# Weight casts of the attention stage issued in bundles at chunk ends, and a reread token tile transposed one product later

## The edit

Jobs count from 0, and the seven products of a job run in the order M4, M5, M1, M2, M3, M7, M6. The four blocks of tile 12 followed M3, M7 and M6 of job 19 and M4 of job 20; now they follow M7 and M6 of job 19 and M4 and M5 of job 20. Tile 13 stays where it was. In attention, tile t of the loop on GpSimd's queue issued the copy `xc` (t = 0, 1, 2) and two casts (t = 2 to 9) between the load of u for the next tile and the store of x1 of this one. Now eight casts follow the store of tile 2, six casts and one copy that of tile 6, two casts and two copies that of tile 10.

```diff
@@ blocks_after(j, m)
     if j == 19:
         if m <= M2:
             out += [(14 + m // 2, m % 2 * 2), (14 + m // 2, m % 2 * 2 + 1)]
-        else:
-            out.append((12, m - M3))
-    if j == 20 and m == M4:
-        out.append((12, 3))
-    elif j == 20 and m <= M3:
+        elif m >= M7:
+            out.append((12, m - M7))
+    if j == 20 and m <= M5:
+        out.append((12, 2 + m))
+    if j == 20 and M5 <= m <= M3:
         out.append((13, m - M5))
@@ GpSimd
+                UD_AT = {2: 8, 6: 6, 10: 2}
+                XC_AT = {6: (0,), 10: (1, 2)}
...
                         g.dma_start(out=u[(t + 1) % 2][:], in_=src
                                     ).then_inc(s_u[(t + 1) % 2].h, 16)
-                    if t < 3:
-                        g.dma_start(out=xc_hh[t], in_=x_h[(t + 13) * 128:(t + 14) * 128, :]
-                                    ).then_inc(s_xc.h, 16)
-                    for _i in range(2):
-                        if t >= 2 and nud < 32:
-                            cast_ud(nud)
-                            nud += 1
                     if t >= 1:
                         pow_x(t - 1)
                     store_x1(t)
+                    for _i in range(UD_AT.get(t, 0)):
+                        cast_ud(nud)
+                        nud += 1
+                    for i in XC_AT.get(t, ()):
+                        g.dma_start(out=xc_hh[i], in_=x_h[(i + 13) * 128:(i + 14) * 128, :]
+                                    ).then_inc(s_xc.h, 16)
```

## The computation

```python
def attn(x, Wqkv, bqkv, Wo, bo):             # x: (8, 2048, 4096)
    qkv = einsum('bsc,cf->bsf', x, Wqkv) + bqkv
    q, k, v = split(qkv)                     # each (8, 2048, 1024)
    a = softmax(q @ k.T / 32)
    return (a @ v) @ Wo + bo                 # back to 4096

def ffn(x, up, down, perm):                  # 16 blocks of 256 columns, hidden 1024
    t = x[:, perm].reshape(-1, 16, 256)
    t = gelu(einsum('bhd,hdm->bhm', t, up), approximate=False)
    t = einsum('bhm,hmd->bhd', t, down)
    return t.reshape(-1, 4096)[:, argsort(perm)]

x = x + layernorm(attn(layernorm(x)))
x = x + layernorm(ffn(layernorm(x)))
```

## The kernel as it stood

| | |
|---|---|
| timed runs | 1613.31, 1844.64, 1896.16 us |
| the profiled execution's own time | 1613.26 us |
| its span on the slowest core (4) | 1611.7 us |
| granted clock, mean of that core | 0.982 |
| PE busy | 1536.9 us (95%) |
| DVE / ACT / POOL busy | 857.0 (53%) / 653.1 (41%) / 205.6 us (13%) |
| chain that ended last | PE 84%, DMA 9%, DVE 3% |
| in the chain: `x_scr<-u`, `u<-x`, `xh<-h_scr` | 2%, 2%, 1% |

### Its profile

How to read it: one execution, slowest core, us unless ns; L and a number is a source line. 1 busy time by engine, 2 the same in 40 slices (tenths; PEclk the granted TensorE clock), 3 DMA queues, 4 the chain that set the end, 5 groups by cost and what they waited for, 6 DMA issues and landing times.

```text
span 1611.7 us, 32287 instructions; the slowest of 8 cores (1599.3 to 1611.7 us)
## 1 busy us (share of the span) xinstructions
PE 1536.9 (95%) x12246; PEld 1182.6 (73%) x12288; DVE 857.0 (53%) x1424; ACT 653.1 (41%) x820; POOL 205.6 (13%) x371
## 2 busy tenths in 40 slices
PE   2889999998999999999999999989999999999995
PEld 2778999887888888854444444434688888888884
DVE  6575666674634434331562633727546656655655
ACT  3331322114010111121452443524767777776775
POOL 4100101010101111010010111101001111211110
PEclk8989999999999999999999999999999999999997
DMA  9995798988698885699376994988976668767755
GB/s 140 165 166 88 122 147 156 174 142 147 116 161 117 132 131 92 124 190 171 79 130 114 182 159 82 199 181 253 308 246 173 185 190 173 211 188 197 182 128 212
DMA packets 156070, 260.10 MB, mean 161 GB/s; under 512 B 99760, under 2 KB 107952, under 8 KB 144304
## 3 DMA queue, kind: packets, MB, share of 16 engines
q0 software_dynamic: 42640, 175.13, 58.2%
q1 hardware_dynamic: 113280, 82.90, 20.9%
HBM read 284.21 MB, written 80.74 MB: 226 GB/s over the span
## 4 chain that ended last, share of the span: by engine, by line
PE 84%; DMA 9%; DVE 3%; issue 2%; ACT 1%; POOL 0%; DVEq 0%; POOLq 0%; ACTq 0%; SPq 0%
PE bank L813 31%; PE ps_f L974 14%; PE ps_m L960 14%; PE ps_p L906 9%; PE ps_p L891 7%; PE ps_s L861 6%; DMA xb<-x 4%; DMA x_scr<-u 2%; DMA u<-x 2%; PE ps_g L771 2%; PE ps_t L745 1%; DMA xh<-h_scr 1%; DMA fb<-wk 1%; DVE pb L1434 1%; DVE obl L1588 1%
## 5 line engine op out<-in xcount | busy, mean ns | idle before, releaser
L813 PE MATMUL bank<-A,fb 128*128 128x256 bf16 x2816 | 317.9, 273 | 1.5 <-DVE A L1238 1.5
L813 PEld LDWEIGHTS bank<-A,fb 128*128 128x128 bf16 x2816 | 275.7, 98 | 34.0 <-issue 1.7
L1155 ACT ACTIVATE midT<-ps_m 128x1024 bf16<-128x1024 f32 x256 | 248.0, 1020 | 117.0 <-PE ps_m L960 116.7
L960 PE MATMUL ps_m<-h2T,ud_sb 128*128 128x256 bf16 x2048 | 244.5, 273 | 0.5 <-ACT midT L1155 0.5
L974 PE MATMUL ps_f<-ud_sb,midT 128*128 128x256 bf16 x2048 | 244.3, 273 | 0.0
L813 PE MATMUL bank<-S,fb 128*128 128x256 bf16 x2112 | 242.3, 273 | 1.1 <-ACT sd L1031 1.1
L906 PE MATMUL ps_p<-wo_sb,oT 128*128 128x512 bf16 x1004 | 222.9, 380 | 6.7 <-DVE pb L1434 5.7
L813 PEld LDWEIGHTS bank<-S,fb 128*128 128x128 bf16 x2112 | 205.3, 98 | 24.6 <-issue 1.4
L960 PEld LDWEIGHTS ps_m<-h2T,ud_sb 128*128 128x128 bf16 x2048 | 200.1, 98 | 24.4 <-issue 0.8
L974 PEld LDWEIGHTS ps_f<-ud_sb,midT 128*128 128x128 bf16 x2048 | 200.3, 98 | 23.2
L906 PEld LDWEIGHTS ps_p<-wo_sb,oT 128*128 128x128 bf16 x1024 | 100.2, 98 | 127.4 <-issue 7.3
(11 more groups left out here) (108 smaller groups left out, 1420.2 us busy)
## 6 DMA issues: line engine op xcount, KB each, us to landing
out<-ob POOLq DMA_DIRECT2D x56, 512.0 KB, 4.3
fb<-wk POOLq DMA_DIRECT2D x32, 512.0 KB, 10.7
fb<-wv POOLq DMA_DIRECT2D x32, 512.0 KB, 9.0
x_scr<-u POOLq DMA_DIRECT2D x16, 1024.0 KB, 16.5
xf<-x_scr SPq DMA_DIRECT2D x16, 1024.0 KB, 6.8
ud_sb<-ud_scr SPq DMA_DIRECT2D x16, 1024.0 KB, 20.1
xq<-x_scr POOLq DMA_DIRECT2D x56, 256.0 KB, 5.7
u<-x POOLq DMA_DIRECT2D x13, 1024.0 KB, 13.8
```

The lines of the kernel that those rows point to most:

```text
L813: i = tn.matmul(to, b_form(s, m)[:, ct, :], a_form(un, m)[:, ct, :], start=(fresh and ct == 0), stop=(ct == 15), skip_group_check=not fresh)
L960: i = tn.matmul(ps_m[h][:, mi, :], up_sb[gi][:, kt, mt, :], h2T[:, 2 * gi + kt, :], start=(kt == 0), stop=(kt == 1))
L1155: s.activation(midT[gg % 2][:, 4 * h:4 * h + 4, :], ps_m[h][:], AF.Gelu).then_inc(s_gel.h, 1)
```

## Timing with the edit

New time over old: 1.0159, so slower.

The changed kernel took 1632.56 to 1642.53 us, against 1612.80 and 1613.31 us before: a ratio of 1.0159 with a 95% interval of 1.0100 to 1.0217. A gain of 7 us was forecast; it is a loss of some 25. In some executions of either kernel the cores of one die show a lower granted clock throughout and take longer; the times and ratios given here leave those out. The eight cores, within 13 us of each other before, now lie between 1606.1 and 1636.3 us in the profiled execution.

What follows compares the result with a forecast made beforehand. TensorE was taken to bound the kernel almost everywhere, so only its idle time in two places could come back: 1613.3 - 6 (attention) - 1.8 (reread tile) = about 1605.5 us. Predicted 1606 us, range 1599 to 1614.

Steps and rivals of the forecast that it cites:

- TensorE's stalls in attention come from DMA at its limit, and the bundles take them away: Attention, chunk end: DMA saturated (1.01) makes store and load of u long; with bundles about 6 of 6.7 us come back.
- The stretch at a chunk's end is free, and the feed-forward stage is untouched: Around av of the second chunk: DMA share 0.36, some 40 us to take a bundle; feed-forward stage unchanged.
- A bundle drains in 20 to 25 us: Attention, chunk boundary: a 4 MB bundle, at 5 us per MB, drains in 20 to 25 us, before the next load of u.
- The strongest danger is a bundle of 40 us that holds up a load of `u`, some 5 us at two of the three boundaries: Next chunk's first tile: slow bundle delays load of u, projections stall some 5 us at two boundaries; about 1621 us.
- The reread tile gains 1.8 us: Reread tile's transposes start one product (1.76 us) later; their 4.5 us wait shrinks to about 2.7, and the 1.8 stays.

## Review

### Why the prediction was wrong

The cause of the loss is one part of the change, the third bundle (two casts and two copies behind the store of tile 10). It is on GpSimd's DMA queue while SyncE's queue issues the first DMA transposes of the feed-forward stage, and the first four of these took 75.49 us instead of 10.65 on the slowest core. The load of `u` for tile 12, issued while both were in flight, took 42.11 us; the x1 sum waits for it, VectorE stops evicting, and TensorE waits 29.9 us in the projections where the same core waited 4.4 before. Put alone into the kernel before, this bundle gave a ratio of 1.0166 [1.0087, 1.0245]; the whole change gave 1.0159. With the third bundle away and no other transfer in the way of a transpose the ratio was 0.9989 [0.9933, 1.0046].

How the bundle does it is shown for the first part: while it drained, until 1097.69 us, the engines served the two queues packet for packet (442 against 441 in 25 us), and a transpose has packets of 256 bytes. For the part after that, in which TensorE stood idle, it stays open why transposes and load went on so slowly.

Step by step:

- *TensorE's stalls in attention come from DMA at its limit, and the bundles take them away.* Right. Between 1040 and 1060 us TensorE is busy 19.89 of 20 us, 15.70 before, and the store of tile 10 goes out at 1050.98 us instead of 1070.18 (slowest cores). What this alone gives back in time is not shown.
- *The stretch at a chunk's end is free, and the feed-forward stage is untouched.* This step failed. It was read from one boundary, 860 to 880 us with a DMA share of 0.36, and the bundles that the prediction priced were those of eight casts and of six casts and a copy; the third was not priced at all. At the third boundary the trace of the kernel before has a DMA share of 0.80 at 1060 to 1080 us, and that stretch belongs to the feed-forward stage's first loads and transposes. It also moves: the prediction made the stores shorter and did not ask what that lets VectorE start earlier. The normalization before those transposes went from 1070.87 to 1052.60 us, into the bundle.
- *A bundle drains in 20 to 25 us.* Mis-sized by nearly two: the eight casts behind the store of tile 2 land in up to 40.8 us on the slowest core, the third bundle, of 3 MB, in up to 43.7. The price of 5 us per MB was an average over loads, stores and casts of a tile (it fits the 212 GB/s of 1040 to 1060 us in the kernel before); the eight casts from DRAM to DRAM cost some 10 (40.8 us for 4 MB written). At the first boundary the changed kernel had little room left: with the third bundle away and the copies put back ahead of the stores, a first bundle of eight casts landed 23 us later and met the transposes of the probabilities there, which took up to 43 us, and that kernel was slower as well, 1.0117 [1.0092, 1.0142].
- *The strongest danger is a bundle of 40 us that holds up a load of `u`, some 5 us at two of the three boundaries.* The bundles did take 40 us, and one load did come late, but not because it queued behind the bundle: on the slowest core the last copy landed 12.4 us after the load was issued, and the load took 30 us more. With the transposes held back until the bundle had landed, that load took 12.4 to 16.3 us on the six cores that had lost no time before attention, and they waited 4.4 to 13.5 us in the projections, where the changed kernel has up to 34.8. The prediction weighed the bundle against the next transfer of its own queue and left out the other queue.
- *The reread tile gains 1.8 us.* Right in the mean: over the eight cores the scores begin at 686.3 us instead of 688.2. By single cores it goes from 6.6 us earlier to 2.9 later, and the parts are not those of the prediction: on core 2 the wait for the reread tile fell from 4.4 us to nothing, where 2.7 was forecast, and a new wait of 3.3 us for ScalarE's eviction appeared. That the sum agrees is partly luck.

Without the collision the loss is gone: ratio 0.9989, and the fastest four executions of that kernel took 1605.73 to 1614.71 us, near the forecast of 1606. A gain over the kernel before is not shown by its interval.

### What to carry to other kernels

Before bulk transfers are moved into a quiet stretch, list what every DMA queue issues in it, for each stretch by itself, and where those issues go once the engines that release them run earlier. A DMA transpose, with its many small packets, is the transfer to keep clear of a bundle on another queue: the same transpose landed after 11.5 us with 9.6 us of a bundle of eight casts beside it, and after 39.8 us where that bundle landed 23 us later. A bundle is priced by the same kind of transfer alone, not by an average over a stage.

### What the runs showed of the hardware that was not expected

A transpose beside a bundle of another queue is slow even with smaller packets there. With the copies issued in halves the queues moved 962 and 930 packets in 30 us, and the four transposes still took 71.12 us on the slowest core.

One thing stays open, and it holds the time in which TensorE stood idle on the slowest core (1105.27 to 1129.57 us). On core 2 of the changed kernel the last copy landed at 1097.69 us, but transposes and the load of `u` crawled on to 1127 us. The two queues there, for 1085 to 1127 us:

```profile
q1 hardware_dynamic: 2098, 0.52, 78.4%
q0 software_dynamic: 301, 2.34, 42.4%
```

The packets are not alternating now; a packet of a transpose itself takes 0.784 x 42 x 16 / 2098 = 0.25 us on average, against 0.357 x 11 x 16 / 3221 = 0.02 us in the kernel before. Two of the eight cores had this long tail (loads of 42 us); on the others the same load took 14 to 24 us. It came again in other kernels: with the copies issued in halves three cores had loads of 32 to 39 us, with the bundle alone put into the kernel before core 1 had one of 38.5. Why the packets themselves became slow, and only on some cores, no run here tells.
